# Second edge layer of a graph network: tile-aligned 256-edge steps replaced by plain 512-edge steps over 32-node windows

## Chip, cores and metric

One core of a Trainium2 chip runs the whole program as one launch. The metric is the time of that launch on the device in microseconds; lower is better.

## What is computed

A graph of 3125 nodes and 103,125 edges (`src`, `dst`; `dst` is sorted, so that a node has 33 edges on average) goes through two equivariant message layers. A node has 64 scalars and 32 vectors, 160 numbers in all. The change is in the second layer; cut to what matters it computes

```python
h = relu(edge_length_embedded @ W_fc1 * (1.0 / np.sqrt(N_BASIS))) * RELU_GAIN     # 10 -> 100
w = h @ W_fc2 * (1.0 / np.sqrt(N_RADIAL))                                         # 100 -> 192
w0, w1, w2, w3 = (w[:, :64], w[:, 64:128], w[:, 128:160], w[:, 160:192])
y0, y1 = l0[edge_src], l1[edge_src]               # 64 and 32 x 3 numbers of the projected source node
m0 = w0 * y0 * e0                                 # e0 and e1: one and three spherical factors of an edge
m1 = (w1 * y0)[:, :, None] * e1[:, None, :]
m2 = (w2 * e0)[:, :, None] * y1
m3 = w3 * jnp.einsum('eud,ed->eu', y1, e1) * INV_SQRT3
s0 = jax.ops.segment_sum(m0, edge_dst, num_segments=N) * inv          # s1, s2, s3 alike
o0 = (s0 @ W_l2_00 + s3 @ W_l2_10) * a / FAN_L2
o1 = (einsum('nud,uw->nwd', s1, W_l2_01) + einsum('nud,uw->nwd', s2, W_l2_11)) * a[..., None] / FAN_L2
x  = _layernorm(x + concatenate([si0 + 0.5 * o0, (si1 + 0.5 * o1).reshape(N, 96)], axis=1))
```

Everything is in float32. In the kernel the four factors of an edge are `sh` (or columns of `rec`).

## The kernel before

The program is a chain of blocks with a barrier of all engines between them. Ahead of each layer `node_projection` multiplies the 25 tiles of 128 nodes with the node weights, writes one half to a table in HBM and keeps the other in `skip`. Layer 0 is `weigh_edges` (202 turns of 512 edges, whose products are scattered by GpSimd's indirect DMAs into rows sorted by source node) and `sum_buckets` (98 buckets of 32 source nodes; each visit of 128 rows is four matmuls, each onto 32 partitions of PSUM). `finish_layer` adds and normalizes. A flag `general`, computed at the start, selects between these fast paths and a general `edge_layer`, whose blocks are jumped over here.

Layer 1 is `edge_layer_sorted`. `plan_steps` counts the edges of each node tile at the start (13 comparisons on VectorE, 12 on ScalarE) and works out, inside the block of `finish_layer(0)`, a table of 432 steps. A step is 256 edges, aligned so that it touches one tile of 128 nodes alone. SyncE loads `radial`, `rec` and `key` of a step (ring of six, three DMAs a step), GpSimd gathers two times 128 node rows (L548), TensorE computes hidden (L566) and weights (L574), ScalarE scales (L628) and spreads the scalars over the three components (L617), VectorE makes products (L674 to L693) and a one-hot of 128 columns (L689), TensorE sums one-hot times `mid` (two matmuls of 384 columns, L586), VectorE adds into `tile_sums` (L654). After all edges `project_sums` turns and projects the 25 tiles, and `finish_layer(1)` normalizes and stores them.

The order on each engine is the order of its own program; waits are explicit semaphore waits, and the loops are unrolled by hand for the first and last rounds.

## Time and profile before

| | |
|---|---|
| median of 3 runs | 3917.37 us (3912.36 to 3919.63) |
| the profiled execution's own time | 3922.11 us |
| its span in the trace | 3920.4 us |
| mean TensorE clock granted | 0.89 of full |
| busy share: TensorE, VectorE, ScalarE, GpSimd | 79%, 61%, 46%, 43% |

The span is cut by barriers into stages, so that the busy shares of the whole say little: each stage has its own limit. In the rows below, times are microseconds from the start of the span; "idle before" is idle time of the engine just ahead of a group of instructions, with what ended it. A float32 matmul shows as two records. The clock is in shares of 2.4 GHz, and has two levels, 0.5 and 1.

### The profile page before, as it was taken

The page shows a single profiled execution, that of the slowest core. Times are in us where ns is not written, and L with a number is a line of the kernel's source. Part 1 is how long each engine was busy: PE and PEld are TensorE (multiplying, and loading weights), DVE is VectorE, ACT ScalarE, POOL GpSimd, SP SyncE. Part 2 cuts the span into 40 slices and gives each one's busy share as a digit, 9 for nine tenths or more (in the row PEclk, how much of TensorE's full clock was granted, in tenths as well). Part 3 has the DMA queues.
Part 4 walks back from the last instruction along what each step waited for, and adds up shares of the span by engine and source line. Part 5 has one row for each costly group of instructions (what it writes and reads, how often), then busy time and mean ns, then how long its engine had stood idle before and what let it go on. Part 6 is the DMA issues. An engine that isn't in the chain of part 4 may idle for free. (4 is left out here: it accounts for less than half of the span.)

```text
span 3920.4 us, 81946 instructions
## 1 busy us (share of the span) xinstructions
PE 3091.9 (79%) x17933; PEld 1918.2 (49%) x17933; DVE 2381.9 (61%) x7908; ACT 1797.2 (46%) x7260; POOL 1692.1 (43%) x1815
## 2 busy tenths in 40 slices
PE   0878777777777776999999388877888888888876
PEld 0545455454454454566666244444444444444445
DVE  8456656565665665555555446666666566666665
ACT  6334333343343433111111246666666666666664
POOL 0255555555555554000000235555555555555551
PEclk9988888888888887999999569899899898998898
DMA  3255545455555554999998022222222222222242
GB/s 98 101 181 181 181 166 179 175 170 180 184 175 171 179 179 163 352 344 349 343 346 294 11 49 58 52 55 54 54 56 55 54 55 54 55 56 55 55 56 38
DMA packets 336097, 549.97 MB, mean 140 GB/s; under 512 B 169334, under 2 KB 234952, under 8 KB 335912
## 3 DMA queue, kind: packets, MB, share of 16 engines
q1 hardware_dynamic: 242984, 304.73, 26.1%
q0 software_dynamic: 93056, 244.62, 19.6%
q8 instruction: 19, 0.31, 0.0%
q14 instruction: 38, 0.31, 0.0%
HBM read 367.13 MB, written 181.99 MB: 140 GB/s over the span
## 5 line engine op out<-in xcount | busy, mean ns | idle before, releaser
L548 POOL DMA_INDIRECT gath<-table,key x864 | 837.9, 970 | 787.6 <-DMA key<-in_keys 375.9
L811 POOL DMA_INDIRECT rows<-sums x806 | 795.0, 986 | 609.7 <-DVE sums L999 384.4
L617 ACT ACTIVATE mid<-sw,rec 128x64 f32<-128x64 f32 x2592 | 665.7, 336 | 290.5 <-PE psum L586 194.4
L586 PE MATMUL psum<-mid,one_hot 128*128 128x384 f32 x1728 | 696.2, 529 | 1.6 <-DVE mid L693 1.6
L654 DVE TENSOR_TENSOR sums<-psum,sums 128x384 f32 x432 | 240.9, 558 | 524.8 <-PE psum L586 343.2
L566 PE MATMUL psum<-radial,w_radial_in 10*100 10x256 f32 x864 | 306.9, 437 | 251.5 <-DMA key<-in_keys 224.9
L1123 PE MATMUL psum<-sums 128*32 128x256 f32 (+3 forms) x7840 | 478.4, 364 | 21.4 <-DVE sums L1205 21.3
L1205 DVE SCALAR_TENSOR_TENSOR sums<-sums 128x128 f32<-128x128 f32 x980 | 334.9, 350 | 186.3 <-PE psum L1123 105.2
L574 PE MATMUL psum<-w_mlp_out,hidA 100*128 100x192 f32 x1728 | 430.7, 375 | 14.9 <-ACT hidA L607 13.5
L863 PE MATMUL psum<-w_mlp_out,sums 128*128 128x448 f32 x808 | 425.6, 612 | 2.0 <-issue 2.0
L994 DVE TENSOR_TENSOR sums<-psum,sums 128x256 f32<-128x256 f32 x404 | 171.9, 425 | 400.3 <-ACT sums L901 327.1
L586 PEld LDWEIGHTS psum<-mid,one_hot 128*128 128x128 f32 x1728 | 345.0, 206 | 135.9 <-issue 34.5
L849 PE MATMUL psum<-sums,w_mlp_mid 128*128 128x256 f32 x404 | 159.3, 483 | 289.2 <-ACT sums L887 189.3
L574 PEld LDWEIGHTS psum<-w_mlp_out,hidA 100*128 100x128 f32 x1728 | 296.2, 208 | 182.7 <-issue 168.7
L566 PEld LDWEIGHTS psum<-radial,w_radial_in 10*100 10x100 f32 x864 | 113.5, 170 | 525.0 <-issue 341.0
L628 ACT ACTIVATE outer<-psum,rec 128x96 f32<-128x96 f32 x864 | 245.4, 335 | 267.9 <-PE psum L574 138.0
L1123 PEld LDWEIGHTS psum<-sums 128*32 128x32 f32 (+1 forms) x7840 | 273.7, 109 | 176.8 <-issue 69.2
L901 ACT ACTIVATE sums<-psum 128x320 f32<-128x320 f32 x404 | 174.1, 431 | 340.4 <-PE psum L863 178.7
L999 DVE TENSOR_TENSOR sums<-psum,sums 128x288 f32<-128x288 f32 x808 | 328.5, 448 | 0.0
L861 PE MATMUL psum<-sums 128*128 128x160 f32 x1616 | 327.6, 331 | 0.0
L861 PEld LDWEIGHTS psum<-sums 128*128 128x128 f32 x1616 | 305.1, 217 | 31.4 <-issue 1.0
L887 ACT ACTIVATE sums<-psum 128x256 f32<-128x256 f32 x202 | 77.3, 383 | 447.0 <-remote 319.1
(207 smaller groups left out, 4083.5 us busy)
## 6 DMA issues: line engine op xcount, KB each, us to landing
sums<-rows SPq DMA_DIRECT2D x294, 631.5 KB, 6.7
same<-in_dst_halves SPq DMA_DIRECT2D x34, 768.0 KB
mid<-in_dst_halves SPq DMA_DIRECT2D x34, 768.0 KB
sums<-table SPq DMA_DIRECT2D x202, 80.0 KB
gath<-table,key POOLq DMA_INDIRECT x864
rows<-sums POOLq DMA_INDIRECT x806
sums<-rows SPq DMA_DIRECT2D x98, 105.2 KB, 6.9
rec<-in_rec SPq DMA_DIRECT2D x432, 22.0 KB
```

Source lines behind the costliest of these rows:

```text
L548: pool.indirect_dma_start(gath[:, u, j, :], None, table, bass.IndirectOffsetOnAxis(ap=key[:, u, j, gather_col:gather_col + 1], axis=0),).t ...
L566: pe.matmul(ps_h[u % 2], mlp_in[:, :], radial[:, u, :], start=True, stop=True).then_inc(h_ready, 1)
L574: mm = pe.matmul(ps_w[u % 3][:, j, :], by_row(hidA[0:NH1, u % 2, :])[:, :, j], mlp_out[:, :], start=True, stop=True)
L586: mm = pe.matmul(ps_sum[u % 2], one_hot[:, u % 2, j, :], mid[:, u % 2, j, 0:D_MID], start=j == 0, stop=j == PAIR - 1)
L617: last = act.activation(mid[:, u % 2, j, 96 * (c + 1):96 * (c + 1) + MUL_S], sw[:, j, :], ACT.Copy, scale=rec[:, u, j, SH + c:SH + c + 1])
L628: last = act.activation(we0[u % 3][:, j, :], ps_w[u % 3][:, j, 64:160], ACT.Copy, scale=rec[:, u, j, SH + 3:SH + 4])
L811: pool.indirect_dma_start(rows, bass.IndirectOffsetOnAxis(ap=row_at[:, u % 3, g:g + 1], axis=0), rows_out[:, u % 3, g, :], None,).then_inc ...
L861: pe.matmul(banks[:, 1, i * D:(i + 1) * D], spread[:, u % 2, at], window[:, u, :], start=True, stop=True)
L863: mm = pe.matmul(banks[:, 0, 0:448], hid_b[:, u % 2, q * P:(q + 1) * P], w["mlp_out0"][:, :], start=True, stop=True)
L999: mul = dve.tensor_tensor(to.rearrange("p k (a n) -> p k a n", a=3), weights[:, i, 128:224].rearrange("p (k n) -> p k n", k=3).unsqueeze(2 ...
L1123: mm = pe.matmul(psum[c * WINDOW:(c + 1) * WINDOW, k % 2, lo:hi], target[:, c, :], row[:, lo:hi], start=i == 0, stop=i == VISITS - 1)
L1205: dve.scalar_tensor_tensor(target, nodes[0:n, k, :].unsqueeze(1).broadcast_to([n, 4, WINDOW]), row[:, ROW - 1:ROW], row[:, FEATURES:FEATUR ...
```

## The change

Layer 1 becomes one block, `sum_windows`, of 202 turns of 512 consecutive edges, eight turns a lap.

- A turn is not aligned to node tiles. Its targets lie within 32 nodes from the first one, so that they fall into at most two neighbouring windows of 32 nodes; `dst & 31` is the column of the one-hot, and the sum of the turn is added twice (`add_step`), under a mask for the window at the turn's first node and one for the next window. The check for that (`span`, now against 31.5 and no longer 127.5, and a new `lag`) goes into the flag `general`. With these inputs the widest turn spans 17 nodes, and the flag stays 0.
- The one-hot of 32 columns is made four times, once for each spherical factor with the factor in it (`spread_rows`); edge products are then only weight times node value (`multiply`), and ScalarE's spreading and scaling are gone. Each of the four is a matmul with 32 output partitions and 160 columns, at its own quarter of PSUM's partitions (`sum_step`). The weights W0 and W1 are merged into `project1`, which takes the four sums to the output.
- A tile of nodes is staged, turned, projected, added and normalized while later edges run: two laps behind (`turn_window`, `project_tile`, `stage_windows`, `take_window`, `finish`), its norm and its store to the output three laps behind. `project_sums` and the work of `finish_layer(1)` go.
- `plan_steps` and its counting go. Targets and factors of all edges are loaded in two DMAs during `node_projection(1)`. The sums' memory is cleared by a GpSimd memset of 16,000 columns in `sum_buckets`; before it was one of 9,984 columns in `node_projection(1)`.

The core of the diff:

```diff
@@ -260,9 +231,28 @@
                 dve.tensor_scalar(window_row[:, :], turn_first, float(NODES_PAD - P), row_iota[:, 0:1], ALU.min, ALU.add).then_inc(checked, 1)
                 dve.tensor_scalar(window_first[:, :], turn_first[0:1, :], float(NODES_PAD - P), None, ALU.min).then_inc(checked, 1)
                 dve.tensor_tensor(span, turn_end, turn_first[0:1, :], ALU.subtract).then_inc(checked, 1)
-                dve.wait_ge(counted, SIGNS + BUCKET_SIGNS)
...
+                dve.scalar_tensor_tensor(lag, iota[0:1, 1:TILES], float(P), turn_first[0:1, 2 * LAP - 1::LAP][:, 0:TILES - 1],
+                                         ALU.mult, ALU.subtract).then_inc(based, 1)
...
+                dve.tensor_scalar(lag, lag, 0.5, 0.0, ALU.is_gt, ALU.add, accum_out=wrong[0:1, 2:3]).then_inc(based, 1)
...
-                dve.tensor_scalar(spare_cols[0:1, 0, 0:TURNS], span, P - 0.5, 0.0, ALU.is_gt, ALU.add,
+                dve.tensor_scalar(spare_cols[0:1, 0, 0:TURNS], span, WINDOW - 0.5, 0.0, ALU.is_gt, ALU.add,
...
+                sum_windows(nc, sem, psum, t_in, v1, free, stage, X, skip, node_vec, mask_here, mask_next, bases, iota, eps_col, general,
+                            ident, w, table[1], out)
...
-def plan_steps(sem, semaphores, sb, psum, below, first_edge, packed_tiles, tile_base, node_iota, before_mask):
...
-def edge_layer_sorted(nc, sem, psum, t_in, rec, key, gath, radial, hidA, outer, sw, mid, one_hot, local,
...
-def project_sums(nc, sem, psum, X, skip, sums_T, moments, node_vec, general, ident, w, tile_sums):
...
             def gather(r, u):
+                s = LAP * r + u
+                if u % HALF_LAP == 0:
+                    pool.wait_ge(keys_loaded[u // HALF_LAP], 16 * r + 16)
+                if not_first(r, u, SLOTS):
+                    pool.wait_ge(product_ready, 2 * (s - SLOTS) + 2)
                 pool.sem_inc(pool_turns, 1)
+                for g in range(TURN):
+                    if isinstance(r, int) and TURN * s + g >= EDGE_TILES:
+                        continue
+                    k = TURN * (u % HALF_LAP) + g
                     pool.indirect_dma_start(
+                        gath[:, u % SLOTS, g, :], None, table,
+                        bass.IndirectOffsetOnAxis(ap=keys[:, u // HALF_LAP, k:k + 1], axis=0),
+                    ).then_inc(gathered[u % SLOTS], 16)
             with wanted(pool):
+                for u in range(LAP):
                     gather(0, u)
...
             def edge_weights(r, u):
+                s = LAP * r + u
                 pe.wait_ge(hid_ready, s + 1)
+                for q in range(2):
+                    if not_first(r, u, 2):
+                        pe.wait_ge(product_ready, 2 * s + q - 3)
+                    for i in range(2):
+                        at = slice((2 * q + i) * P, (2 * q + i + 1) * P)
+                        mm = pe.matmul(pair_bank(u, q)[:, i, :], hid[0:NH1, u % 2, at], w["mlp_tile1"][:, :], start=True, stop=True)
+                    mm.then_inc(w_ready, 1)
+            def sum_step(r, u):
+                s = LAP * r + u
                 if not_first(r, u, 2):
                     pe.wait_ge(added, s - 1)
+                pe.wait_ge(spread_ready, s + 1)
+                pe.wait_ge(product_ready, 2 * s + 2)
+                for g in range(TURN):
+                    for c in range(4):
+                        lo = 0 if c == 0 else D
+                        mm = pe.matmul(sum_bank(u)[c * WINDOW:(c + 1) * WINDOW, :], spread[:, u % 2, g, c, :],
+                                       products[:, u % 2, g, lo:lo + D], start=g == 0, stop=g == TURN - 1)
                 mm.then_inc(sum_psum, 1)
+            def turn_window(u, t):
+                if u == 0:
+                    pe.wait_ge(staged, t + 1)
+                    if not_first(t, 0, 1):
+                        pe.wait_ge(summed, t)
+                if u > 0:
+                    pe.wait_ge(taken, 4 * t + u)
+                for h in range(2):
+                    mm = pe.transpose(ps_turned[:, h * P:(h + 1) * P], stage[:, u, h * HALF_ROW:(h + 1) * HALF_ROW], ident[:, :])
+                mm.then_inc(turned, 1)
+            def project_tile(t):
+                pe.wait_ge(taken, 4 * t + 4)
+                for h in range(2):
+                    for c in range(4):
+                        mm = pe.matmul(ps_out, sums_T[:, h, c, :], project[:, h, c, :], start=h + c == 0, stop=h + c == 4)
+                mm.then_inc(projected, 1)
             def turn(r, u):
+                t = tile_of(r, 2)
+                if exists(*ahead(r, u, 2)):
+                    hidden(*ahead(r, u, 2))
+                if exists(*ahead(r, u, 1)):
+                    edge_weights(*ahead(r, u, 1))
+                if t is not None and 1 <= u < 5:
+                    turn_window(u - 1, t)
+                if t is not None and u == 5:
+                    project_tile(t)
                 if exists(r, u):
+                    sum_step(r, u)
...
+            def stage_windows(r, t):
+                if not_first(t, 0, 1):
+                    act.wait_ge(turned, 4 * t)
+                act.wait_ge(added, min(LAP * r - 1, TURNS) if isinstance(r, int) else LAP * r - 1)
+                act.activation(stage[:, 0:4, :], acc[:, bass.ds(4 * t, 4), :], ACT.Copy).then_inc(staged, 1)
+            def take_window(u, t):
+                if u == 0 and not_first(t, 0, 1):
+                    act.wait_ge(projected, t)
+                act.wait_ge(turned, 4 * t + u + 1)
+                act.activation(sums_T[:, :, :, u * WINDOW:(u + 1) * WINDOW].rearrange("p h c n -> p (h c) n"),
+                               ps_turned.rearrange("p (k n) -> p k n", n=WINDOW), ACT.Copy).then_inc(taken, 1)
...
+            def spread_rows(r, u):
+                s = LAP * r + u
+                if not_first(r, u, 2):
+                    dve.wait_ge(sum_psum, s - 1)
+                for g in range(TURN):
+                    last = dve.scalar_tensor_tensor(
+                        spread[:, u % 2, g, :, :], iota[:, 0:WINDOW].unsqueeze(1).broadcast_to([P, 4, WINDOW]),
+                        dst_f[:, bass.ds(TURN * s + g, 1)],
+                        sh[:, bass.ds(TURN * s + g, 1), :].rearrange("p o c -> p (o c)").unsqueeze(2).broadcast_to([P, 4, WINDOW]),
+                        ALU.is_equal, ALU.mult)
+                last.then_inc(spread_ready, 1)
+            def multiply(r, u, q):
+                s = LAP * r + u
+                if q == 0:
+                    missing = 32 if isinstance(s, int) and s == TURNS - 1 else 0
+                    dve.wait_ge(gathered[u % SLOTS], 64 * uses(r, u) + 64 - missing)
+                dve.wait_ge(w_ready, 2 * s + q + 1)
+                wt, node = pair_bank(u, q), gath[:, u % SLOTS, 2 * q:2 * q + 2, :]
+                to = products[:, u % 2, 2 * q:2 * q + 2, :].rearrange("p i (k n) -> p i k n", k=2)
+                dve.tensor_tensor(to[:, :, :, 0:MUL_S], wt[:, :, 0:2 * MUL_S].rearrange("p i (k n) -> p i k n", k=2),
+                                  node[:, :, 0:MUL_S].unsqueeze(2).broadcast_to([P, 2, 2, MUL_S]), ALU.mult)
+                for i in range(2):
+                    last = dve.tensor_tensor(to[:, i, :, MUL_S:D].rearrange("p k (c n) -> p k c n", c=3),
+                                             wt[:, i, 2 * MUL_S:192].rearrange("p (k n) -> p k n", k=2).unsqueeze(2)
+                                             .broadcast_to([P, 2, 3, MUL_V]),
+                                             node[:, i, MUL_S:D].rearrange("p (c n) -> p c n", c=3).unsqueeze(1)
+                                             .broadcast_to([P, 2, 3, MUL_V]), ALU.mult)
+                last.then_inc(product_ready, 1)
+            def add_step(r, u, k):
+                s = LAP * r + u
+                at = ((packed[0] >> (7 * k)) & 127).with_bounds(min_val=0, max_val=WINDOWS - 2)
                 if not_first(r, u, 1):
                     dve.wait_ge(added, s)
                 dve.wait_ge(sum_psum, s + 1)
+                here, after = row(acc, at), row(acc, at + 1)
+                dve.scalar_tensor_tensor(here, sum_bank(u), mask_here[:, bass.ds(s, 1)], here, ALU.mult, ALU.add)
+                dve.scalar_tensor_tensor(after, sum_bank(u), mask_next[:, bass.ds(s, 1)], after, ALU.mult, ALU.add).then_inc(added, 1)
+            def finish(r, u):
+                t = tile_of(r, 2)
+                if t is not None and u == 6:
+                    dve.wait_ge(projected, t + 1)
...
+                if u % HALF_LAP == 0 and (exists(*ahead(r, u, 2)) or exists(*ahead(r, u, -1))):
+                    packed[0] = dve.value_load(bases[0:1, bass.ds(2 * r + u // HALF_LAP, 1)], min_val=0, max_val=2 ** 31 - 1)
+                later, earlier = ahead(r, u, 1), ahead(r, u, -1)
+                if exists(*later):
+                    spread_rows(*later)
+                    multiply(*later, 0)
+                if exists(*earlier):
+                    add_step(*earlier, u % HALF_LAP)
+                if exists(*later):
+                    multiply(*later, 1)
+                finish(r, u)
...
                 pool.wait_ge(nodes_ready, QUARTERS)
+                pool.memset(sums[:, :, :, :].rearrange("p c t d -> p (c t d)"), 0.0)
                 run(pool, turn)
...
+            if edges is not None:
+                for k in ("dst", "sh"):
+                    to = v1[k] if k == "sh" else v1[k].bitcast(I32)
+                    sp.dma_start(to, edges[k + "_tiles"]).then_inc(edges_ready, 16)
...
-                pool.memset(tile_sums[:, 0:TILES + 1, :], 0.0)
...
-            if plan:
-                plan["scalar"](act)
...
```

**Order on TensorE, the loop over edges of layer 1.** One step of 256 edges before (`hidA` is the hidden layer, `mid` the messages, `psum` its banks; two steps make 512 edges):

```order
L566 MATMUL psum<-radial,w_radial_in 100x256 [waits e_edges_loaded2,e_actA]
L572 REGISTER_ALU [waits e_mid]
L574 MATMUL psum<-w_mlp_out,hidA 128x192 [waits e_actA]
L574 MATMUL psum<-w_mlp_out,hidA 128x192
L586 MATMUL psum<-mid,one_hot 128x384 [waits e_spread,e_mid,e_added]
L586 MATMUL psum<-mid,one_hot 128x384
```

and one turn of 512 edges in the changed kernel, in a place where a node tile's window is turned too (`work` is the memory that holds the edges' tiles):

```order
L507 MATMUL psum<-work,w_radial_in 100x512 [waits e_edges_loaded2,e_actA]
L515 ISA [waits e_actA]
L518 MATMUL psum<-w_mlp_tile,work 128x192 [waits e_part]
L518 MATMUL psum<-w_mlp_tile,work 128x192
L515 REGISTER_ALU
L518 MATMUL psum<-w_mlp_tile,work 128x192 [waits e_part]
L518 MATMUL psum<-w_mlp_tile,work 128x192
L542 MATMUL psum<-ident,stage 80x128 [waits e_msg]
L542 MATMUL psum<-ident,stage 80x128
L526 REGISTER_ALU [waits e_spread,e_added]
L530 MATMUL psum<-work 32x160 [waits e_part]
L530 MATMUL psum<-work 32x160 x15
```

Sixteen matmuls of 160 columns onto 32 partitions stand where four of 384 columns onto 128 partitions stood, and the two window transposes of a node tile stand ahead of them.

**Order on GpSimd, the gathers of layer 1.** Before, two gathers a step behind a wait for the step's keys:

```order
L545 REGISTER_ALU [waits e_edges_loaded1]
L548 DMA gath<-table,key 128x160 [waits e_mid]
L548 DMA gath<-table,key 128x160
L545 REGISTER_ALU [waits e_edges_loaded2]
L548 DMA gath<-table,key 128x160 [waits e_mid]
L548 DMA gath<-table,key 128x160
```

and now, four a turn behind a wait for the products of four turns ago, with a wait for keys every fourth turn:

```order
L479 ISA [waits e_edges_loaded0]
L485 DMA work<-table,work 128x160 [waits e_part]
L485 DMA work<-table,work 128x160 x3
L479 ISA
L485 DMA work<-table,work 128x160 [waits e_part]
L485 DMA work<-table,work 128x160 x3
```

The gather itself is the same instruction; 806 of them remain of 864.

**Order on VectorE, one turn of the changed loop** (`psum` is read for the weights and for the sums):

```order
L614 ISA x2
L614 SCALAR_TENSOR_TENSOR work<-iota,work 128x128
L626 ISA [waits e1_gathered2]
L629 TENSOR_TENSOR work<-psum,work 128x4x64 [waits e_w]
L632 TENSOR_TENSOR work<-psum,work 128x2x96 x2
L647 REGISTER_ALU [waits e_sum_psum,e_added]
L647 REGISTER_ALU
L647 ISA
L647 SCALAR_TENSOR_TENSOR sums<-psum,mask_here,sums 128x160
L648 ISA
L648 SCALAR_TENSOR_TENSOR sums<-psum,mask_next,sums 128x160
```

The first two rows stand four times in a turn, those of L629 and L632 twice; ISA and REGISTER_ALU are address and register instructions.

## Rows read from the trace of the kernel before

**Rows 1.** Stages (start:end length, busy and count per engine, clock, DMA share, GB/s).

```profile
140.00:1530.00 1390.00, 1039.31 (x4405) 704.95 (x4405) 846.82 (x2393) 545.58 (x2597) 782.75 (x793) 0.85 0.52 175
1560.00:2130.00 570.00, 563.50 (x8336) 350.30 (x8336) 330.90 (x977) 94.86 (x377) 33.17 (x99) 0.99 1.00 346
2217.00:2280.00 63.00, 52.63 (x150) 34.61 (x150) 26.03 (x75) 9.47 (x25) 8.06 (x1) 0.50 0.10 32
2285.00:3864.00 1579.00, 1316.89 (x4320) 741.14 (x4320) 1005.95 (x3888) 1016.59 (x3888) 837.88 (x864) 0.92 0.27 54
```

**Rows 2.** Groups by line of the edge loop, 2285 to 3864 us.

```profile
L548 POOL DMA_INDIRECT gath<-table,key x864 | 837.9, 970 | 787.6 <-DMA key<-in_keys 375.9 <-issue 293.6 <-DVE mid L693 118.1
L566 PE MATMUL psum<-radial,w_radial_in 10*100 10x256 f32 x864 | 306.9, 437 | 251.5 <-DMA key<-in_keys 224.9 <-issue 25.1 <-ACT hidA L607 0.7
L654 DVE TENSOR_TENSOR sums<-psum,sums 128x384 f32 x432 | 240.9, 558 | 524.8 <-PE psum L586 343.2 <-issue 165.1 <-remote 16.0
L617 ACT ACTIVATE mid<-sw,rec 128x64 f32<-128x64 f32 x2592 | 665.7, 336 | 290.5 <-PE psum L586 194.4 <-issue 74.9 <-DVE sw L674 14.7
L628 ACT ACTIVATE outer<-psum,rec 128x96 f32<-128x96 f32 x864 | 245.4, 335 | 267.9 <-PE psum L574 138.0 <-issue 58.4 <-remote 42.6
```

**Rows 3.** GpSimd in order of time, two steps of the edge loop.

```profile
3003.25 0.95 POOL L548 DMA_INDIRECT gath<-table,key  x1 [1.68 <-DMA key<-in_keys]
3004.50 0.94 POOL L548 DMA_INDIRECT gath<-table,key  x1 [0.30 <-issue]
3005.90 0.94 POOL L548 DMA_INDIRECT gath<-table,key  x1 [0.45 <-issue]
3007.15 1.03 POOL L548 DMA_INDIRECT gath<-table,key  x1 [0.30 <-issue]
```

**Rows 4.** TensorE in order of time, one step at clock 1 and the next start.

```profile
3002.41 0.67 PE L566 MATMUL psum<-radial,w_radial_in 10*100 10x256 f32 x2 [0.93 <-DMA key<-in_keys]
3003.01 0.92 PE L574 MATMUL psum<-w_mlp_out,hidA 100*128 100x192 f32 x4
3003.77 1.46 PE L586 MATMUL psum<-mid,one_hot 128*128 128x384 f32 x4
3005.16 0.66 PE L566 MATMUL psum<-radial,w_radial_in 10*100 10x256 f32 x2
```

**Rows 5.** TensorE in `sum_buckets`, transposes and ten visits at clock 1.

```profile
2132.27 0.44 PE L1134 MATMUL psum<-ident,sums 128*128 128x128 f32 x2
...
2132.84 4.80 PE L1123 MATMUL psum<-sums 128*32 128x160 f32 x80
```

**Rows 6.** TensorE at the loop's start, clock 0.5.

```profile
2291.50 1.65 PE L574 MATMUL psum<-w_mlp_out,hidA 100*128 100x192 f32 x4
2293.08 1.17 PE L566 MATMUL psum<-radial,w_radial_in 10*100 10x256 f32 x2
```

**Rows 7.** VectorE in order of time, at the loop's end.

```profile
3860.67 0.28 DVE L687 TENSOR_TENSOR mid<-outer,gath 128x128 f32<-128x128 f32 x1
3860.87 0.42 DVE L689 TENSOR_TENSOR one_hot<-node_iota,local 128x256 f32<-128x256 f32 x1
3861.20 0.22 DVE L692 TENSOR_TENSOR mid<-psum,outer 128x64 f32<-128x64 f32 x1
```

**Rows 8.** The scalar-tensor-tensor group of `sum_buckets`, 1560 to 2130 us.

```profile
L1205 DVE SCALAR_TENSOR_TENSOR sums<-sums 128x128 f32<-128x128 f32 x857 | 294.7, 351 | 175.6 <-PE psum L1123 101.9 <-DMA sums<-rows 29.4
```

**Rows 9.** The start: VectorE's counting group, 0 to 80 us.

```profile
L251 DVE TENSOR_SCALAR_CACHE_REDUCE sums<-sums 128x806 f32<-128x806 f32 x13 | 12.9, 993 | 0.6
```

**Rows 10.** ScalarE in `finish_layer(0)`: table load, last plan work, first square.

```profile
2159.56 1.28 ACT L441 ACT_TABLE_LOAD   x1 [8.38 <-PEq L1510]
...
2172.37 0.26 ACT L2047 ACTIVATE sums<-skip 128x64 f32<-128x64 f32 x1
```

**Rows 11.** `node_projection(1)`: GpSimd's memset, VectorE's copies beside and after it.

```profile
2216.65 8.42 POOL L1419 MEMSET sums<- 128x9984 f32 x1 [35.68 <-POOLq L1959]
2216.69 9.07 DVE L1325 COPY stage<-X 128x160 f32<-128x160 f32 x5 [1.65 <-PEq L1959]
...
2228.59 0.23 DVE L1325 COPY stage<-X 128x160 f32<-128x160 f32 x1
```

**Rows 12.** In order of time: first gather, last add, `project_sums`, norm, last store.

```profile
2286.11 1.10 POOL L548 DMA_INDIRECT gath<-table,key  x1 [61.04 <-DMA key<-in_keys]
...
3863.60 0.56 DVE L654 TENSOR_TENSOR sums<-psum,sums 128x384 f32 x1 [1.45 <-PE psum L586]
...
3872.30 0.49 PE L1255 MATMUL psum<-ident,sums 128*128 128x128 f32 x3
3872.50 0.32 DVE L1290 TENSOR_TENSOR skip<-psum,skip 128x160 f32<-128x160 f32 x1 [0.17 <-PE psum L1263]
3872.63 0.98 PE L1263 MATMUL psum<-w_out,midT 128*128 128x160 f32 x6
...
3873.44 0.49 PE L1255 MATMUL psum<-ident,sums 128*128 128x128 f32 x3
...
3906.84 1.76 DVE L2026 BATCH_NORM_AGGREGATE moments<-moments 128x2 f32<-128x6 f32 x25 [8.36 <-issue]
...
3915.38 0.68 SPq L1975 DMA_DIRECT2D out<-X  x1
```

707 lines of the change are left out of this document (289 added, 418 removed).

## Prediction

> **What bounds the kernel now.** I read the table of stages first [rows 1]. The span of 3920.4 us is cut by barriers, and only the last long stage, the edge loop of layer 1, is rewritten. It takes 1579 us for 432 steps, 3.66 us a step. No engine is full in it: TensorE is busy 1317 of 1579 us, ScalarE 1017, VectorE 1006, GpSimd 838, and the DMA engines 0.27.
>
> The groups by line show who waits for what [rows 2]. GpSimd's gathers wait 376 us for `key`, TensorE's first matmul waits 225 us for it too, and VectorE waits 343 us for the sums in PSUM. Those waits come of a ring whose loads start late. Where nothing is late, a step takes 3002.41 to 3005.16, 2.75 us [rows 4], for 256 + 384 + 768 = 1408 columns: 1.95 ns a column. At the low clock the 384 columns of L574 take 2291.50 to 2293.08, 4.1 ns a column [rows 6]. So before, TensorE has a floor of 432 × 2.75 = 1188 us and loses the rest to key waits and to the clock (0.92 in the mean).
>
> GpSimd starts one gather 1.25 us after another, and 1.40 us after where a new step's instructions lie between [rows 3]. Its floor for 864 gathers is 1.14 ms, not far under TensorE's.
>
> **The edge loop after.** 202 turns of 512 edges replace the 432 steps; what each engine must do in a turn:
>
> - GpSimd: 806 gathers of the same form, four a turn. 3 × 1.25 + 1.40 = 5.15 us [rows 3], which is 5.0 if nothing lies between them. Waits for keys come once in four turns, and gathers may run four turns ahead.
> - TensorE: 512 + 4 × 192 = 1280 columns for hidden layer and weights, 2.5 us. Then four groups of four matmuls of 160 columns, each of the four on its own quarter. The nearest row is a visit of `sum_buckets`, four such matmuls of 160 to 256 columns: ten take 4.80 us, 0.48 each [rows 5]. By columns alone it would be 160 × 1.95 = 0.31. So 1.2 to 1.9 us; I take 1.7, nearer to the visit, since a group loads four new one-hots too. A node tile adds eight transposes of 128 columns and eight matmuls of 160 columns, 8 × 0.25 + 8 × 0.31 = 4.5 us every eight turns, 0.56 a turn. Sum 4.7 us (4.3 to 5.0) at the full clock, twice that, some 9 us, at the low one.
> - VectorE: starts in sequence show 0.20 us for 128 columns and 0.33 for 256 [rows 7]. The scalar-tensor-tensor of 128 columns takes 351 ns busy [rows 8], against 280 for a plain product [rows 7]; I take a pitch of 0.27. A turn has 4 × 0.27 (`spread_rows`) + 2 × (0.33 + 2 × 0.27) (`multiply`, the 192-column products by the same measure) + 2 × 0.30 (`add_step`) + 0.2 (`finish`) = 3.6 us. Its 14 or 15 register instructions are new: L654 had three, and 165.1/432 = 0.38 us of unexplained idle ahead of it [rows 2], 0.13 each. None hidden would be 1.9 us; all hidden 0. So 3.6 to 5.5; I take 4.2, since a register instruction only costs where the work ahead of it has ended.
> - ScalarE loses the 2592 activations of L617 and the 864 of L628 [rows 2], and keeps one of 512 columns a turn and the node tile's copies. It is under 2 us.
> - SyncE loads keys and `radial` once per four turns, in place of three DMAs a step; the DMA share was 0.27 [rows 1] and falls.
>
> The largest is GpSimd: 5.15, with a little for the key waits 5.2 us a turn. TensorE at 4.7 fits under it only at the full clock. If a share h of the work runs at the low clock, its turn takes 4.7 × (1 + h) or so, and GpSimd keeps the pace up to h = 0.1; gathers four turns ahead smooth short stretches, and dips are then caught up. In the dense stage `sum_buckets` the clock was 0.99 and in this loop 0.92 [rows 1]. I take 201.5 turns (806/4) × 5.2 = 1048, and 6.5 us from the last gather to the last add (its landing, two products, the sum). That is 1054 against 3864.16 − 2286.11 = 1578 us [rows 12]: **−524**. The bounds are 5.0 (1014) and 5.5 (1115), VectorE with nothing hidden.
>
> A rule speaks against the column tiles. The Trainium skill (TensorEngine Tiling (Array Packing), Key Properties) says that changing the tiling mode, not just the tile, drains TensorE, and a turn here changes to four column tiles and back. The row nearest to it has the first visit start 2132.84 after transposes that start at 2132.27 and take 0.44 [rows 5]: at most 0.13 us between. By the row, two changes a turn are at most 0.26 us, which GpSimd's pace hides up to TensorE's 4.96; by the rule with a drain of a whole matmul's length, TensorE would come near rival one's time.
>
> **The other parts.**
>
> - Setup: 13 counting operations of 993 ns on VectorE go [rows 9], 12.9 us; new masks, bases and `lag` are smaller operations, an estimated 3.4 us from their widths of 202 columns and less. −9.5 (bounds −13 to −5: ScalarE counts beside it, and goes too).
> - The plan: in `finish_layer(0)` ScalarE works on the plan from the end of its table load, 2160.84, to 2172.37, before its first square [rows 10]. −11.5 (bounds −11.5 to −8, if VectorE's part is late then).
> - The memset of 9984 columns took 8.42 us, and five copies of VectorE beside it took 9.07 us where one takes 0.23 [rows 11]: 7.9 us, −8. The new one has 16,000 columns, 13.5 us by the same rate, beside the first buckets. There DMA sets the pace (share 1.00) and VectorE is busy 331 of 570 us [rows 1]. I take +4 of 0 to 13.5, since a stage whose DMAs are late regains part.
> - The two loads of targets and factors in `node_projection(1)` lie beside 63 us with a DMA share of 0.10 [rows 1]: 0. Without that cover they are 2.1 MB (103,168 edges × 5 × 4 bytes), about 6 us at the 346 GB/s of [rows 1].
> - The tail: from the last add, 3864.16, to the end 56.2 us [rows 12]. Now tile 23 has three windows left, and tile 24 all. A cycle of transposes, copy and projection took 3872.30 to 3873.44, 1.14 us [rows 12]. So 3 × 1.14 + a projection and its add 1.3; staging 0.5 + 4 × 1.14 + 1.3; then seven small operations of 0.3 with their hand-over, 3: 14 us. The last store takes 5.0 to the end, and blocks jumped over in 8.4 [rows 12]. 28 in place of 56.2: −28 (−35 to −20).
>
> The sum is −9.5 − 11.5 − 8 + 4 − 524 − 28 = −577. The span becomes 3343, the profiled execution 1.7 more, and as that execution lay 4.7 above the median: **3340 us**.
>
> A second rule concerns the memset. The Trainium skill (GPSIMD Engine Reference, Specifications) says that GpSimd shares its memory interfaces with VectorE and contends with instructions of two SBUF inputs. The copies in [rows 11] agree with a blocking of that kind, 9.07 us against 1.2. By that rule L1205, whose inputs both lie in SBUF, would stand for all of the memset, and the sum would be 3350.
>
> **Rivals.**
>
> 1. TensorE sets the pace, by its clock or because a group of four costs more than 0.48. For: `weigh_edges` is a loop of 512-edge turns too and had 0.85, with 6.9 us a turn; idle gaps in a turn may pull the clock down, which keeps TensorE behind. Against: 0.99 where TensorE had no gaps [rows 1]. At 0.85, h = 0.3: mean 4.7 × 1.18 to 1.25 = 5.5 to 5.9 us a turn, +60 to +140 us: 3400 to 3480; with 5.3 it begins at 3360. Chance 0.25.
> 2. VectorE sets the pace, its register instructions not hidden: 5.3 to 5.5 us, 3360 to 3400. For: 0.13 us each in [rows 2]. Against: 3.6 us of work leaves 1.6. Chance 0.12.
> 3. The column tiles run one after another. Sixteen × 0.31 = 5.0 in place of 1.7, TensorE at 8.0 us a turn, +564: 3900, within 0.5% of before. Against: [rows 5], where 80 records, half of 160 columns, took 4.80 us. Chance 0.04.
> 4. Slower than before: one turn spans 32 nodes or more, `general` becomes 1, and both layers go the general way, with two gathers and two scatters for each 256 edges, 4 × 1.25 = 5 us of GpSimd [rows 3]. 404 × 5 × 2 = 4040 us for the two layers, where the fast ways take 1390 + 570 + 1054: 4370. It decides from a span of 32; the widest is 17. Chance 0.01.
>
> **How the numbers follow.** The forecast, GpSimd's pace at 5.0 to 5.3 us and the small terms by their bounds, is 3290 to 3360 and has 0.57. Leaving out 3 and 4 and the upper part of 1, the range is 3290 to 3440, with 0.86 or so. A difference under 0.2% (7.8 us) is about what a measurement of this kernel cannot tell from none. Faster has 0.97, within it 0.01, slower 0.02.
>
> **What would show it.** The gathers' starts 1.25 us apart with hardly a wait for keys, and GpSimd near 0.8 busy in the loop, would show the pace; a wait of gathers for products (`e_part`) would show rival 1 or 2, and then the clock in the table of stages, or VectorE's idle time put down to issue, tells which. A visit of sixteen matmuls near 1.7 us shows the column tiles. `finish_layer(0)` should begin its squares at the table load's end, and `sum_buckets` be at most 14 us longer. The forecast is wrong if a gather beside the new VectorE work takes over 1.3 us, or if TensorE's clock falls under 0.9.

## The result and the profile after

The changed kernel takes 3769.79 us (median of 10, 3737.80 to 3777.41) against 3911.72 us before (median of 10): a ratio of 0.962, 95% interval 0.958 to 0.965. It is faster, but by 142 us, not by the 577 of the forecast (3340 us, range 3290 to 3440). The profiled execution has a span of 3763.0 us, 157.4 less than before.

The table of stages of the changed kernel, with the columns of [rows 1]:

```profile
146.00:1530.00 1384.00, 1037.91 (x4428) 704.08 (x4427) 852.44 (x2418) 545.59 (x2615) 789.22 (x806) 0.86 0.52 177
1560.00:2130.00 570.00, 566.36 (x8332) 353.74 (x8332) 331.19 (x968) 94.57 (x380) 31.55 (x93) 1.00 0.98 336
2270.00:3735.00 1465.00, 1263.44 (x8938) 776.38 (x8938) 726.52 (x2558) 170.96 (x338) 760.21 (x782) 0.73 0.22 54
```

The places where a term of the sum begins or ends, first of the changed kernel in order of time (a memset of GpSimd in `weigh_edges`, layer 0's first block; the memset of 16,000 columns, TensorE's first and last bucket work, ScalarE's table load and first square, VectorE's copies, the first gather, the last add, the last store):

```profile
135.29 1.38 POOL L814 MEMSET sums<- 128x1536 f32 x1 [132.12 <-issue]
1534.35 13.43 POOL L1101 MEMSET sums<- 128x16000 f32 x1
1538.41 6.85 PE L1119 MATMUL psum<-work 128*32 128x160 f32 x72 [18.91 <-DVE work L1201]
...
2124.11 4.06 PE L1141 MATMUL psum<-w_share,work 96*64 96x160 f32 x16 [0.53 <-ACT work L1177]
2134.66 1.28 ACT L2004 ACT_TABLE_LOAD   x1 [10.60 <-PEq L1449]
2135.95 0.26 ACT L2004 ACTIVATE work<-skip 128x64 f32<-128x64 f32 x1
2180.27 1.24 DVE L1259 COPY stage<-X 128x160 f32<-128x160 f32 x6 [1.65 <-PEq L1899]
2239.66 1.05 POOL L485 DMA_INDIRECT work<-table,work  x1 [131.55 <-DMA work<-in_src_keys]
...
3737.14 0.38 DVE L648 SCALAR_TENSOR_TENSOR sums<-psum,mask_next,sums 128x160 f32 x1
3752.70 0.32 SPq L453 DMA_DIRECT2D out<-X  x1
```

and the same three places of layer 0 in the kernel before, which [rows 10 to 12] don't hold:

```profile
146.85 1.38 POOL L819 MEMSET sums<- 128x1536 f32 x1 [143.58 <-issue]
1565.32 7.87 PE L1123 MATMUL psum<-sums 128*32 128x160 f32 x104 [20.22 <-DVE sums L1205]
...
2151.23 2.39 PE L1145 MATMUL psum<-w_share,sums 96*64 96x160 f32 x16 [0.53 <-ACT sums L1181]
```

Cut at these places, the 157.4 us come apart as follows.

| stretch | before | after | measured | forecast |
|---|---|---|---|---|
| setup, to layer 0's memset | 146.9 | 135.3 | −11.6 | −9.5 |
| `weigh_edges`, to the first bucket | 1418.5 | 1403.1 | −15.4 | 0 |
| `sum_buckets`, to its last projection | 585.9 | 585.7 | −0.2 | +4 |
| to the first square (the plan) | 21.1 | 11.8 | −9.3 | −11.5 |
| to the first gather (copies) | 113.7 | 103.7 | −10.0 | −8 |
| edge loop, first gather to last add | 1578.1 | 1497.9 | **−80.2** | **−524** |
| tail | 56.2 | 25.5 | −30.7 | −28 |

`weigh_edges` is the same code on both sides. In the profiles of twelve of the changed kernel's variants below it took 1381.1 to 1416.9 us, so the 15.4 are its own scatter. All that is left to explain is the edge loop: 202 turns at 7.4 us in place of 5.2.

The groups by line in the loop, 2290 to 3720 us:

```profile
L485 POOL DMA_INDIRECT work<-table,work x774 | 752.5, 972 | 670.4 <-DVE work L632 451.4 <-issue 218.9
L530 PE MATMUL psum<-work 128*32 128x160 f32 x6210 | 456.4, 377 | 174.2 <-issue 172.6 <-DVE work L632 0.8
L614 DVE SCALAR_TENSOR_TENSOR work<-iota,work 128x128 f32<-128x128 f32 x780 | 223.3, 346 | 554.7 <-remote 513.5 <-PE psum L530 35.1 <-issue 5.3
L574 ACT ACTIVATE work<-psum 100x512 f32<-100x512 f32 x195 | 116.4, 597 | 1104.3 <-remote 621.4 <-PE psum L507 432.9 <-issue 50.0
```

A gather costs what it did, 972 ns against 970 in [rows 2], and GpSimd is idle for 670 us, mostly for products: it isn't the pace. Two things are new in size against [rows 2]. TensorE stands 172.6 us in the middle of `sum_step` for nothing that the profile shows ("issue"), between matmuls that wait for nothing. And VectorE and ScalarE wait 513.5 and 621.4 us for a "remote" (16.0 and 42.6 in [rows 2]): their wait ended with a signal, but no instruction that gives it had ended in the 1.5 us before. One stretch in order of time shows both (weight loads left out):

```profile
2531.25 0.95 POOL L485 DMA_INDIRECT work<-table,work  x1 [0.30 <-issue]
...
2532.51 0.96 POOL L485 DMA_INDIRECT work<-table,work  x1 [0.30 <-DVE work L632]
2532.83 1.10 PE L507 MATMUL psum<-work,w_radial_in 10*100 10x512 f32 x2
2533.77 0.95 POOL L485 DMA_INDIRECT work<-table,work  x1 [0.30 <-issue]
2533.85 1.57 PE L518 MATMUL psum<-w_mlp_tile,work 100*128 100x192 f32 x8
...
2535.35 1.00 PE L530 MATMUL psum<-work 128*32 128x160 f32 x19
2536.29 0.96 POOL L485 DMA_INDIRECT work<-table,work  x1 [0.30 <-issue]
2536.83 0.47 PE L530 MATMUL psum<-work 128*32 128x160 f32 x4 [0.47 <-issue]
2536.91 0.60 ACT L574 ACTIVATE work<-psum 100x512 f32<-100x512 f32 x1 [8.27 <-remote]
...
2537.55 0.30 PE L530 MATMUL psum<-work 128*32 128x160 f32 x1 [0.25 <-issue]
2538.29 0.31 PE L530 MATMUL psum<-work 128*32 128x160 f32 x1 [0.45 <-issue]
2538.86 0.96 POOL L485 DMA_INDIRECT work<-table,work  x1 [0.30 <-issue]
2539.72 0.33 PE L530 MATMUL psum<-work 128*32 128x160 f32 x2 [1.12 <-issue]
2539.76 0.42 DVE L629 TENSOR_TENSOR work<-psum,work 128x256 f32<-128x256 f32 x1 [1.51 <-remote]
```

The hidden layer (L507) is done on TensorE at 2533.93. ScalarE has nothing else to do and waits for just that, and starts at 2536.91, 3.0 us later. The weights (L518) are done at 2535.4, and VectorE starts on them at 2539.76, 4.3 us later; for 1.1 us of that it made one-hots, for the rest it waited. From 2536.4 TensorE itself goes forward a few instructions at a time, some 0.72 us apart. From 2531.25 to 2539.8 GpSimd issues gathers 1.26 us apart without a pause; TensorE is back at its usual rate at 2541.2. Over the loop, L574 starts more than 1 us after L507's end in 86 of the 202 turns; the sum of these delays is 386 us, and more than half of them are of 3 to 6 us. And TensorE, with these stops, runs at a mean clock of 0.73 (0.92 in [rows 1]).

The trace also records when a semaphore went up, which tells a late signal from a slow receiver. Of TensorE's signals between 2300 and 3000 us 405 are recorded: 202 come within 0.06 us of the end of their instruction, 177 more than 1 us after it. Of VectorE's 362 are recorded and of ScalarE's 125, and all of these come within 0.06 us. (Some are missing from the trace: 441, 445 and 162 were due.) So it is TensorE's signals that are late.

So I set up theory G: long runs of indirect gathers on GpSimd hold up TensorE's signals and its stream of instructions. (The first expectations below call it theory R.) Its first rival C: TensorE's clock falls by itself, since its work comes in bursts (rival 1 of the prediction). Fetching instructions is not it: the two instruction queues carry 16 packets between 2300 and 3050 us here, and 11 in the run with fixed rows below, which has no late signal.

### The profile page after: what moved, and what is told of

The parts are those of the page before. It is cut to its first block and busy times, and to the rows that moved or that the text cites. A ratio compares the mean times of both kernels' runs of the same rounds, so it can differ in the third digit from the quotient of the medians.

```text
span 3763.0 us, 77152 instructions
## 1 busy us (share of the span) xinstructions
PE 3032.5 (81%) x22464; PEld 1938.7 (52%) x22464; DVE 2064.3 (55%) x6467; ACT 923.0 (25%) x3658; POOL 1623.1 (43%) x1729
## 5 line engine op out<-in xcount | busy, mean ns | idle before, releaser
L485 POOL DMA_INDIRECT work<-table,work x806 | 783.3, 972 | 819.2 <-DVE work L632 459.6
L530 PE MATMUL psum<-work 128*32 128x160 f32 x6464 | 475.0, 378 | 184.8 <-issue 182.9
L614 DVE SCALAR_TENSOR_TENSOR work<-iota,work 128x128 f32<-128x128 f32 x808 | 231.2, 346 | 582.8 <-remote 539.7
L1119 PE MATMUL psum<-work 128*32 128x256 f32 (+3 forms) x7840 | 478.8, 364 | 19.6 <-DVE work L1201 19.3
L518 PEld LDWEIGHTS psum<-w_mlp_tile,work 100*128 100x128 f32 x1616 | 358.4, 251 | 237.8 <-issue 166.1
L518 PE MATMUL psum<-w_mlp_tile,work 100*128 100x192 f32 x1616 | 442.4, 431 | 13.0 <-issue 12.9
L530 PEld LDWEIGHTS psum<-work 128*32 128x32 f32 x6464 | 261.1, 134 | 363.9 <-issue 317.5
L1201 DVE SCALAR_TENSOR_TENSOR work<-work 128x128 f32<-128x128 f32 x980 | 336.4, 350 | 184.9 <-PE psum L1119 104.0
L574 ACT ACTIVATE work<-psum 100x512 f32<-100x512 f32 x202 | 120.6, 597 | 1164.8 <-remote 654.2
L1119 PEld LDWEIGHTS psum<-work 128*32 128x32 f32 (+1 forms) x7840 | 274.4, 109 | 174.0 <-issue 67.9
L507 PE MATMUL psum<-work,w_radial_in 10*100 10x512 f32 x404 | 303.5, 839 | 15.9 <-issue 8.5
L629 DVE TENSOR_TENSOR work<-psum,work 128x256 f32<-128x256 f32 x404 | 169.3, 419 | 181.3 <-remote 79.6
```

The source lines that it names most:

```text
L485: pool.indirect_dma_start(gath[:, u % SLOTS, g, :], None, table, bass.IndirectOffsetOnAxis(ap=keys[:, u // HALF_LAP, k:k + 1], axis=0),).t ...
L507: pe.matmul(ps_h, w["radial_in1"][k:k + NB1, :], radial[k:k + NB1, u // HALF_LAP, :], start=True, stop=True).then_inc(h_ready, 1)
L518: mm = pe.matmul(pair_bank(u, q)[:, i, :], hid[0:NH1, u % 2, at], w["mlp_tile1"][:, :], start=True, stop=True)
L530: mm = pe.matmul(sum_bank(u)[c * WINDOW:(c + 1) * WINDOW, :], spread[:, u % 2, g, c, :], products[:, u % 2, g, lo:lo + D], start=g == 0, s ...
L614: last = dve.scalar_tensor_tensor(spread[:, u % 2, g, :, :], iota[:, 0:WINDOW].unsqueeze(1).broadcast_to([P, 4, WINDOW]), dst_f[:, bass.ds ...
L1119: mm = pe.matmul(psum[c * WINDOW:(c + 1) * WINDOW, k % 2, lo:hi], target[:, c, :], row[:, lo:hi], start=i == 0, stop=i == VISITS - 1)
```

## Experiments

"Late" is the count of the 202 turns in which ScalarE starts more than 1 us after the end of the hidden layer's second record. It is 86 in the changed kernel. Ratios are to the kernel before; the changed kernel's is 0.962. Clocks of single runs are means from 2290 to 3000 us.

**Less lead** (same work):

```diff
-                if not_first(r, u, SLOTS):
-                    pool.wait_ge(product_ready, 2 * (s - SLOTS) + 2)
+                if not_first(r, u, 2):
+                    pool.wait_ge(product_ready, 2 * (s - 2) + 2)
```

> Same work as the changed kernel; GpSimd may gather only two turns ahead of the products, not four. Theory R (long runs of gathers, issued back to back, hold up the semaphores and the instruction streams of the other engines, and TensorE's clock falls behind that): runs of eight gathers become runs of four, the silences over 4 us go, the mean clock of the edge loop rises from 0.73 to above 0.85, a turn takes 5.2 to 6.0 us in place of 7.3, the kernel 3350 to 3500 us. Theory C (TensorE's clock falls by itself, since its work comes in bursts, and TensorE then sets the pace): the gathers were never late, so nothing changes or a few waits are added, 3740 to 3850 us with a clock of 0.73.

It took 3768.26 us, ratio 0.965, 87 late, at a clock of 0.73. That is what theory C expected, but the edit failed as a test between the two: runs of eight gathers stayed (61, where the changed kernel has 62), since in the 5 us that four gathers take the next wait is met already.

**Waits by pairs** (same work; gathers 0 and 1, and 2 and 3, each behind half the products of three turns ago):

```diff
+                    if g % 2 == 0:
+                        if not_first(r, u, 3):
+                            pool.wait_ge(product_ready, 2 * (s - 3) + g // 2 + 1)
```

> Same work as the changed kernel; each pair of gathers waits for one half of the products of three turns ago, in place of four gathers behind the products of four turns ago. Theory R: runs get shorter than eight but not as short as with two turns, 3400 to 3650 us. Theory C: 3740 to 3800 us, as before this edit.

3719.66 us, ratio 0.952, 84 late: 1.0% better than the changed kernel by their ratios to before (0.952/0.962), and outside both theories' ranges.

**Half the gathers** (the third and fourth of a turn left out):

```diff
-                for g in range(TURN):
+                for g in range(2):
```

> Leaves out the third and fourth gather of each turn; their edges use the node rows of the first two. All other work of the loop stands. Theory R: a full lead of four turns is now eight gathers, and GpSimd needs 2.5 us a turn; runs of eight become rare once the loop is steady and a turn falls to TensorE's or VectorE's own time, 4.0 to 5.0 us: 3100 to 3350 us. Theory C: TensorE's work is the same and the gathers were not waited for, so 3700 to 3780 us.

**Fixed rows** (the indirection left out; the same bytes, also issued by GpSimd):

```diff
-                    pool.indirect_dma_start(gath[:, u % SLOTS, g, :], None, table, bass.IndirectOffsetOnAxis(...))
+                    pool.dma_start(gath[:, u % SLOTS, g, :], table[k * P:(k + 1) * P, :])
```

> Leaves out the indirection: GpSimd issues as many DMAs of the same bytes (128 rows of 640 bytes), each from a fixed place of the table. Theory R, if it hangs on GpSimd making descriptors for indirect rows: the issue is cheaper and the silences go, 3100 to 3400 us. If it hangs on the bytes that arrive: as the changed kernel, 3700 to 3780 us. Theory C: 3700 to 3780 us.

Half the gathers took 3115.71 us (ratio 0.797, 17 late), fixed rows 3104.24 us (0.794, 0 late). That refutes C as stated: TensorE has the same matmuls in both, and its clock is 1.00. With fixed rows, a stretch of the loop by engines and two turns in order of time:

```profile
2280.00:3060.00 780.00, 780.00 (x8493) 535.11 (x8494) 684.15 (x2429) 166.23 (x327) 399.33 (x754) 1.00 0.33 98
```

```profile
2603.57 1.10 PE L504 MATMUL psum<-work,w_radial_in 10*100 10x512 f32 x2
...
2604.60 1.57 PE L515 MATMUL psum<-w_mlp_tile,work 100*128 100x192 f32 x8
2604.70 0.60 ACT L571 ACTIVATE work<-psum 100x512 f32<-100x512 f32 x1 [3.15 <-PE psum L504]
2604.79 2.12 POOL L485 DMA_DIRECT2D work<-table  x4 [1.63 <-DVE work L629]
...
2606.09 1.29 PE L527 MATMUL psum<-work 128*32 128x160 f32 x32
...
2607.32 1.10 PE L504 MATMUL psum<-work,w_radial_in 10*100 10x512 f32 x2
```

TensorE is busy for all of the 780 us, a turn takes 3.75 us here and 4.15 in the mean with the node tiles' work, and ScalarE starts 0.03 us after the hidden layer's end (2604.67). All 783 signals of TensorE that are recorded between 2300 and 3000 us come within 0.06 us. With half the gathers 105 of 739 still come more than 1 us late, but TensorE is busy for 709 of 710 us: a late signal costs nothing where no engine waits for it long. These DMAs move more bytes a second (98 against 54 GB/s) through the same software queue, so neither bytes nor the queue hold up the signals.

One rival stays. Both edits also shorten GpSimd's turn (a fixed-row DMA keeps it busy 0.53 us, an indirect one 0.97), so that TensorE never waits for gathers. GpSimd's 5.1 us a turn might starve a TensorE that needs 4.15, its clock fall, and the slow TensorE then set the pace. Fixed rows with GpSimd held at 5.1 us a turn would have told, and weren't run. Against it as the whole story stand the late signals themselves, and the kernel before (below), where GpSimd's floor (1.25 + 1.40 = 2.65 us a step [rows 3]) is no longer than TensorE's 2.75.

**Which part of a gather.** All four gathers of a turn stay indirect, but with indices 0 to 31, so that the scattered rows are left out:

```diff
-                        bass.IndirectOffsetOnAxis(ap=keys[:, u // HALF_LAP, k:k + 1], axis=0),
+                        bass.IndirectOffsetOnAxis(ap=dst_i[:, k:k + 1], axis=0),
```

> Leaves out the random rows: the same four indirect gathers a turn, but their indices are the targets' columns 0 to 31, so that all rows come from one place of the table. Theory G (GpSimd's making of descriptors from indices holds up TensorE's signals, whatever the rows): no change, 3720 to 3790 us, and TensorE's hidden-layer signal still comes over 1 us late in a third or more of the turns. Theory M (the reads of scattered rows in memory do it): as with fixed rows, 3100 to 3350 us.

3759.06 us, ratio 0.966, 80 late: as the changed kernel. It is the indirect instruction, not where the rows lie.

**Pauses.** Two kernels wait for landings (same work), before each turn's four gathers, and before each two:

```diff
+                if not_first(r, u, 1):
+                    pool.wait_ge(gathered[(u - 1) % SLOTS], 64 * uses(r, u - 1) + 64)
```

> Same work as the changed kernel; GpSimd waits, before the four gathers of a turn, until those of the turn before have landed. That adds a pause of about 1 to 2 us after every four, so that GpSimd alone would need 6.0 to 7.0 us a turn. Theory R (gathers without pauses hold up the signals of the other engines): the silences over 4 us go and the clock rises over 0.85; a turn takes GpSimd's 6.0 to 6.7 us, the kernel 3500 to 3650 us, faster than the changed kernel though GpSimd is slower. Theory W (only the summed time of the gathers counts, pauses or not): 7.3 us plus the pauses, 3770 to 3950 us.

> Same work; GpSimd waits for the landing after every two gathers, so never more than two follow each other without a pause. GpSimd alone would need 7 to 9 us a turn. Theory R: no silences, a clock of 0.9 or more where TensorE isn't starved, GpSimd's own pace: 3700 to 4000 us. Theory W: 4000 us or more.

The first took 3735.87 us (0.958, 38 late), the second 4144.97 us (1.060, 0 late). A wait for the landing turned out to cost 2.35 us, so that GpSimd alone needs 7.1 and 9.1 us a turn, and that is the loop's pace in both (7.26 and 9.26). This group of the first of them, 2290 to 3000 us, shows what the pauses did:

```profile
L532 PE MATMUL psum<-work 128*32 128x160 f32 x3136 | 204.0, 427 | 75.8 <-DVE work L634 74.1 <-issue 1.2
```

Where `sum_step` stood 172.6 us for "issue", it stands 1.2 in half the time, and the late turns' delays sum to 58 us in place of 386. The signals are mostly freed, but the pause costs what it gives: my 3500 to 3650 us was wrong, since I had put it at 1 to 2 us. Theory W fell here too, if narrowly (3770 or more); in the second kernel its "4000 us or more" is what came, and theory R's 3700 to 4000 missed.

Theory R's clocks were wrong in both: 0.64 where I had expected over 0.85, and 0.52 where I had expected 0.9. In the second no hidden-layer signal is late, and TensorE waits for products behind a slow GpSimd. So late signals aren't needed for a low clock; a TensorE that waits is enough.

Two kernels put GpSimd's own small memsets there, 56 columns behind each gather, or 224 behind four (the first shown):

```diff
+                    pool.memset(v["pause"][:, 56 * g:56 * g + 56], 0.0).then_inc(paused, 1)
```

> Same work, and behind each gather a small GpSimd memset of 56 columns, with no waiting for landings: gathers start 1.5 us apart and GpSimd needs about 6.0 us a turn. Theory G with a share (the signals get through where GpSimd is off the gathers for a moment): late signals become rarer, 3450 to 3700 us. If only long pauses free them: 3740 to 3850 us.

> Same work, and one memset of 224 columns behind the four gathers of a turn, a pause of about 0.6 us: 5.7 us a turn for GpSimd. Theory G with a share: 3500 to 3720 us. If only pauses of 2 us or more free the signals: 3740 to 3800 us.

The first took 3666.59 us (0.939, 82 late, their sum 313 us), the second 3762.42 us (0.963, 87 late). A breath behind each gather gains 2.4%, though GpSimd has more to do; one breath behind four gains nothing. Late turns became shorter, not rarer as expected. The first kernel also waits longer between turns, so that its gathers come in runs of four (194 times), where the second keeps its runs of eight (64 times); which of the two gains the 2.4% isn't parted.

**Was it so before?** The kernel before, its indirection in layer 1 left out:

```diff
-                    pool.indirect_dma_start(gath[:, u, j, :], None, table, bass.IndirectOffsetOnAxis(...))
+                    pool.dma_start(gath[:, u, j, :], table[j * P:(j + 1) * P, :])
```

> The kernel before; leaves out the indirection of its gathers in layer 1: each reads fixed rows. Theory G (GpSimd's indirect gathers hold up TensorE's signals, and did so before the change too, so that the loss was already in the 3.66 us of a step): a step falls to 2.75 to 3.1 us, the kernel to 3530 to 3680 us. Rival L (the keys' loads are late by themselves, as the prediction read the waits): within 60 us of before, 3850 to 3920 us.

It took 3528.26 us, ratio 0.903 (0.900 to 0.905), 2 us below theory G's range and far from rival L's. From first gather to last add it takes 1197 us, 2.77 a step. TensorE's steps in order of time, the stretch by engines, and GpSimd's group in it:

```profile
2601.31 0.67 PE L563 MATMUL psum<-radial,w_radial_in 10*100 10x256 f32 x2
...
2604.06 0.67 PE L563 MATMUL psum<-radial,w_radial_in 10*100 10x256 f32 x2
```

```profile
2300.00:3300.00 1000.00, 1000.00 (x3639) 575.11 (x3638) 841.77 (x3276) 853.63 (x3275) 395.83 (x728) 1.00 0.31 72
```

```profile
L548 POOL DMA_DIRECT2D gath<-table x728 | 395.8, 548 | 604.4 <-DMA key<-in_keys 601.1 <-issue 2.7
```

The loads of [rows 2] were not late of themselves. Nothing was done about them here: GpSimd waits even more for `key`, 601 us of the 1000, and TensorE is never idle. What was lost before the change went with the indirection.

**Does TensorE's length count?** 12 of the 16 column-tiled matmuls of a turn left out:

```diff
-                for g in range(TURN):
+                for g in range(1):
```

> The changed kernel; leaves out the column-tiled matmuls of three of the four edge tiles of a turn (4 of 16 stand). All gathers stand. Theory G: TensorE's signals stay late in a third of the turns, but it needs 1.2 us less a turn at the full clock and 2.5 less at the low one: 6.0 to 6.8 us a turn, 3500 to 3660 us. Rival P (TensorE's own length sets the pace, the late signals cost nothing of themselves): the pace falls to GpSimd's 5.1 us, 3300 to 3360 us.

3638.07 us, ratio 0.930, 74 late, 6.8 us a turn. Rival P, with its 5.1 us a turn, is out. But the run doesn't show that the late signals count by themselves: the clock is 0.56, and TensorE is busy 603 of 710 us, 5.8 us a turn, for work that would take it some 3.2 at the full clock (an estimate: the 4.15 us of the run with fixed rows, less 12 of its 16 matmuls of 1.23 us). Most of what keeps it above GpSimd's 5.1 is the low clock, and 1.0 us a turn is idle.

**A version faster than both.** GpSimd waits for TensorE's own signals (same work):

```diff
                     pool.wait_ge(product_ready, 2 * (s - SLOTS) + 2)
+                    pool.wait_ge(h_ready, s)
...
+                    if g == 2 and not_first(r, u, SLOTS):
+                        pool.wait_ge(w_ready, 2 * s - 2)
```

> Same work; the first two gathers of a turn wait for TensorE's hidden layer three turns back, the last two for its weights, so that GpSimd stops by itself when TensorE's signals don't get through. Theory G: runs without a pause become two to four, a held signal gets out soon, clock above 0.8, 3350 to 3650 us. If the pauses come too late to help TensorE: 3700 to 3800 us.

> The changed kernel; every gather of a turn but the first waits for its own signal of TensorE three turns back (weights of either half, sums). Against the variant with two waits a turn, which took 3627 us: if shorter runs still help, 3450 to 3600 us; if the waits now cost more than they free, 3640 to 3800 us.

> As the variant with two waits a turn, but for signals of four turns back in place of three. If the gain came of stopping GpSimd as soon as TensorE's signals stall, more lead stops it later: 3640 to 3760 us. If it came of something else in the waits: 3600 to 3640 us.

With two waits a turn it took 3627.00 us (0.929, interval 0.926 to 0.931), 3.4% better than the changed kernel by their ratios; with a wait for each gather 3622.78 us (0.924, 0.918 to 0.930), between the two ranges expected; with signals one turn older 3627.93 us (0.929), in the range of "something else in the waits". The three agree, so neither finer pacing nor a quicker stop is what gains. In the first, late turns are nearly as many (83), but their sum is 243 us, not 386; its clock is 0.76, and not above 0.8 as expected. What in these waits gives the 3.4% isn't settled.

## Why the prediction was wrong, step by step

- **The step that failed** is the sentence "The largest is GpSimd: 5.15, with a little for the key waits 5.2 us a turn", with the term −524 that rests on it, measured −80. It takes the engines' lengths one by one and lets the largest set the pace. Each length was right or too large at the full clock: GpSimd's pitch held (1.26 us, forecast 1.25), with fixed rows VectorE is busy 684 of 780 us, 3.6 us a turn as its work was summed, and keeps up with a turn of 4.15 (forecast 4.2 with its registers), and TensorE's turn is 4.15 for 4.7. What was not in the sum is that TensorE is held up while GpSimd issues indirect gathers (86 late turns against 0 with fixed rows), and that its clock then falls to 0.73. The forecast let GpSimd keep the pace only while at most a tenth of the work ran at the low clock, and trusted that "dips are then caught up"; they weren't.
- **How the 3.3 us a turn divide** (7.4 against 4.15 with fixed rows; an estimate from the table of stages). TensorE is idle 1465 − 1263 us in 198 turns, 1.0 us each, nearly all of it the stops in `sum_step`. The other 2.2 us are longer busy time, 6.4 us a turn at a clock of 0.73 for 4.15 at 1.00. So the larger part is paid through the clock. That the stops bring the clock down is argued from the runs in which both are gone; no run keeps the stops at the full clock.
- **The reading before it failed too.** "Those waits come of a ring whose loads start late" took [rows 2] for a cause. With fixed rows those waits cost nothing (2.77 us a step). [rows 4], the good step of 2.75 us, was what the loop does without the disturbance, and the 3.66 us of the mean already held it. Per gather the loop took 1578/864 = 1.83 us before and 1498/806 = 1.86 us after: that number, carried over, would have said 1475 us, and wasn't asked for. It is no constant, though: with half the gathers the loop took 842/404 = 2.08 us for each.
- **Rival 1** came nearest: "idle gaps in a turn may pull the clock down". The clock fell to 0.73, and both signs that the prediction named for it came: gathers wait 451 us for products, and the clock is under 0.9. But it put the cause in TensorE's own work, and its 5.5 to 5.9 us were too short. The same matmuls run at 1.00 where nothing stops TensorE (fixed rows), and at 0.52 where it waits for a slow GpSimd with no hidden-layer signal late (two gathers for each landing).
- **Rivals 2 to 4** are out. VectorE keeps pace with a turn of 4.15 us. The column tiles run side by side. `general` stayed 0.
- **The column tiles.** Sixteen matmuls take 2607.32 − 2606.09 = 1.23 us, 0.31 for each four, the bound by columns and not the visit's 0.48. Of a drain at a change of tiling (the Trainium skill, TensorEngine Tiling (Array Packing), Key Properties) no trace here shows a cost: the turn's rows with fixed rows leave no gap. (The 0.13 us that the prediction read out of [rows 5] hold two more small transposes, L1135 and L1136, so that they say nothing of a change.)
- **The small terms** held: setup −11.6 (−9.5), plan −9.3 (−11.5), copies −10.0 (−8), tail −30.7 (−28). The large memset took 13.43 us (13.5) and cost nothing (+4 forecast): `sum_buckets` is 0.2 us shorter. The 13.5 of the prediction's second rule (the Trainium skill, GPSIMD Engine Reference, Specifications: contention with VectorE instructions in a 2-port performance mode or with two SBUF inputs) did not come. L1201, the L1205 of before, has two SBUF inputs, and the sixteen that ran beside the memset took 350 ns in the median, as L1205 does without one (351 in [rows 8]). The copies of [rows 11] have one input, so the prediction rested on the wrong half of that sentence: the first copy was held to the memset's end, 8.47 us, and the others took 0.23. Whether they ran in such a mode no trace shows. The two groups:

```profile
L1201 DVE SCALAR_TENSOR_TENSOR work<-work x16: 344/350/352, 1537.9 to 1547.2; 128x128 f32<-128x128 f32 x15, 64x128 f32<-64x128 f32 x1
L1325 DVE COPY stage<-X x5: 224/230/8473, 2216.7 to 2225.5; 128x160 f32<-128x160 f32 x5
```

(shortest, median and longest in ns; first of the changed kernel, beside its memset, then of the kernel before, beside its own.) In the changed kernel six copies with no memset beside them take 1.24 us.

## What to carry to other kernels

Don't bound a loop by the largest engine alone where GpSimd issues indirect DMAs: ask first what a step costs per gather in the kernel that runs, and try the same loop once with fixed rows. Here that took 44% off the changed loop and 24% off the one before, and in the one before GpSimd's shorter issue doesn't explain it, as TensorE's floor was already no shorter than GpSimd's. The waits that a profile names in such a loop ("key", "remote", "issue") can be where the loss lands and not where it comes from. And look at the granted clock beside the stops: an engine that is stopped for 1 us a turn can lose twice that to the clock. Fewer indirect instructions were worth more here than shorter work elsewhere: half of them left out took 650 us off, three quarters of the summing 130.

## What the runs showed of the hardware

While indirect gathers follow each other 1.26 us apart, many of TensorE's semaphore signals come late (the hidden layer's in 86 of 202 turns, more than half of these by 3 to 6 us) and its instructions are issued some 0.72 us apart. As many DMAs of fixed rows from the same engine do none of it. Rows near each other do as much as scattered ones. The signals of VectorE and ScalarE that the trace of the changed kernel records came within 0.06 us of their instructions' ends, 362 and 125 of them between 2300 and 3000 us. A TensorE that waits loses its clock also without late signals: 0.52 in the run where GpSimd waits for every second landing. What in the indirect instruction does it no run here tells.
